# Two evaluation layers on Trainium2: a ring of 12 raw tiles, one buffer of sums, and another order of pair kinds

**Profiler page.** How to read it: one execution, slowest core, us unless ns; L and a number is a source line. 1 busy time by engine, 2 the same in 40 slices (tenths; PEclk the granted TensorE clock), 3 DMA queues, 4 the chain that set the end, 5 groups by cost and what they waited for, 6 DMA issues and landing times.

```text
span 114.4 us, 1407 instructions
## 1 busy us (share of the span) xinstructions
PE 110.7 (97%) x515; PEld 89.1 (78%) x515; DVE 102.7 (90%) x128; ACT 70.9 (62%) x69; POOL 14.1 (12%) x29
## 2 busy tenths in 40 slices
PE   5999999999999999999999999999999999999982
PEld 2588888888888888888888888888888888788950
DVE  0579799999999999999999999999999999995861
ACT  4446776789689934999906999790770997000000
POOL 2000000000006000023000027993000000000000
PEclk9999999999999999999999999999999999999999
DMA  3999999999989999999999999999880000000000
GB/s 92 310 345 407 424 424 416 412 412 416 412 263 423 297 267 282 369 417 401 229 275 405 416 405 180 240 330 376 315 356 7 0 0 0 0 0 6 0 0 1
DMA packets 7438, 29.53 MB, mean 258 GB/s; under 512 B 1264, under 2 KB 1272, under 8 KB 7432
## 3 DMA queue, kind: packets, MB, share of 16 engines
q1 hardware_dynamic: 6056, 26.22, 58.5%
q0 software_dynamic: 1376, 3.23, 15.0%
HBM read 29.45 MB, written 0.00 MB: 257 GB/s over the span
## 4 chain that ended last, share of the span: by engine, by line
PE 91%; DMA 3%; DVE 2%; issue 1%; ACT 0%; SPq 0%; DVEq 0%
PE acc L438 53%; PE p L484 6%; PE p L483 6%; PE p L482 6%; PE acc L483 5%; PE acc L484 5%; PE acc L482 5%; PE acc L536 4%; DMA raw<-packed 3%; DVE clipped L407 1%; PE p L571 0%; ACT high L266 0%; DVE clipped L410 0%; PE p L553 0%; PE p L546 0%
## 5 line engine op out<-in xcount | busy, mean ns | idle before, releaser
L266 ACT ACTIVATE high<-raw 128x1280 fp32r<-128x1280 f32 (+3 forms) x45 | 44.8, 1031 | 8.3 <-DMA raw<-packed 8.2
L311 DVE TENSOR_TENSOR low<-raw,high 128x1280 fp32r<-128x1280 f32 (+3 forms) x33 | 30.6, 961 | 2.1 <-ACT high L266 1.6
L292 ACT ACTIVATE sums_high<-sums 128x1280 fp32r<-128x1280 f32 x16 | 20.2, 1272 | 16.1 <-DVE sums L336 14.4
L438 PE MATMUL acc<-high 128*128 128x512 f32 (+1 forms) x90 | 27.9, 392 | 0.1
L438 PE MATMUL acc<-high,low 128*128 128x512 f32 (+1 forms) x90 | 27.4, 385 | 0.0
L438 PE MATMUL acc<-low,high 128*128 128x512 f32 (+1 forms) x90 | 26.5, 384 | 0.0
L374 DVE TENSOR_TENSOR sums_low<-sums,sums_high 128x1280 fp32r<-128x1280 f32 x16 | 23.1, 1482 | 0.0
L438 PEld LDWEIGHTS acc<-high 128*128 128x128 f32 x90 | 16.8, 191 | 4.6 <-DVE high L356 0.6
L438 PEld LDWEIGHTS acc<-high,low 128*128 128x128 f32 x90 | 16.9, 190 | 3.4
L438 PEld LDWEIGHTS acc<-low,high 128*128 128x128 f32 x90 | 16.6, 188 | 3.4
L384 DVE TENSOR_TENSOR low<-raw,high 128x2560 fp32r<-128x2560 f32 x5 | 13.9, 2820 | 0.0
(11 more groups left out here) (78 smaller groups left out, 112.4 us busy)
## 6 DMA issues: line engine op xcount, KB each, us to landing
raw<-packed SPq DMA_DIRECT2D x38, 640.0 KB, 9.2
low<-packed POOLq DMA_DIRECT2D x6, 512.0 KB, 9.2
raw<-packed SPq DMA_DIRECT2D x2, 384.0 KB, 4.3
raw<-packed SPq DMA_DIRECT2D x2, 256.0 KB, 4.1
w_sb<-w1t POOLq DMA_DIRECT2D x1, 64.0 KB, 7.6
w_diag<-w2t POOLq DMA_DIRECT2D x4, 4.0 KB, 6.5
w_diag<-w3t POOLq DMA_DIRECT2D x4, 0.1 KB, 6.5
b_col<-b POOLq DMA_DIRECT2D x4, 0.1 KB, 6.5
```

The lines of the kernel that those rows point to most:

```text
L266: nc.scalar.activation(high[:, s, cols], raw[:, s, cols], ACT.Copy).then_inc(high_ready, 1)
L292: nc.scalar.activation(sums_high[:, b, cols], sums[:, b, cols], ACT.Copy).then_inc(sums_high_ready, 1)
L311: nc.vector.tensor_tensor(low[:, s, cols], raw[:, s, cols], high[:, s, cols].bitcast(f32), ALU.subtract).then_inc(low_ready, 1)
L438: return nc.tensor.matmul(acc[side * HB + hb][:, cols], w[:, s, hb * P:(hb + 1) * P], x[:, s, start + cols.start:start + cols.stop], start ...
```

**Timings so far.**

| what | value |
|---|---|
| time, median of 3 | 116.34 us |
| profiled execution, time / span | 116.15 us / 114.4 us |
| TensorE busy | 110.7 us, 97% |
| VectorE busy | 102.7 us, 90% |
| ScalarE busy | 70.9 us, 62% |
| GpSimd busy | 14.1 us, 12% |
| granted TensorE clock, mean | 0.999 |
| DMA traffic | 29.53 MB, 258 GB/s over the span |

**Task.**

```python
wh = clip(white_features @ W_ft.T, 0, 1)      # 512x5120 @ 5120x256
bh = clip(black_features @ W_ft.T, 0, 1)      # 512x5120 @ 5120x256
x = relu(concatenate([wh, bh], axis=1) @ W1.T + b1)   # 512x512 @ 512x32
x = relu(x @ W2.T + b2)                               # 32x32
y = (x @ W3.T + b3) * side_to_move[:, None]           # 512x1
```

**Change tried.** The raw tiles get a ring of 12, the rounded ones keep 8. To make room, the sums have one buffer instead of two (their split parts keep two), and the buffers of the end (`clipped`, `u2`, `shared`) lie in the sums and in the raw ring. `PAIRS` is another string: 9 S instead of 8, 5 D instead of 3, 6 C instead of 9, and the last S is now the pair just before the last one. The small parameters are loaded by GpSimd four at a time behind each D pair's transfers, instead of all at once after tile 16 has been used.

```diff
 RING = 8
-TURNS = KT // RING
+RAW_RING = 12
-PAIRS = "CCCCSCCSDSSDSCDSSSCC"
+PAIRS = "CCCCSCSDSDSDSSDSDSSC"
-PARAMS_AFTER = 2 * RING
+PARAMS_AT_ONCE = 4
...
-        raw_flat = sb("raw", [P, RING * ROW])
+        raw_flat = sb("raw", [P, RAW_RING * ROW])
-        sums = sb("sums", [P, SUM_BUFS, SUMS])
+        sums = sb("sums", [P, SUMS])
...
+        clipped = sums[:, 0:GROUPS * BATCH].rearrange("p (g n) -> p g n", g=GROUPS)
+        u2 = sums[:, GROUPS * BATCH:SUMS]
+        spare = (KT - RAW_RING) % RAW_RING * ROW
+        shared = raw_flat[:, spare:spare + GROUPS * BATCH].rearrange("p (g n) -> p g n", g=GROUPS)
...
-            for t in range(RING, KT):
-                sync.wait_ge(low_ready, split_through(t - RING))
-                if transferred(t - RING):
-                    sync.wait_ge(negated, transfers_through(t - RING))
-                sync.dma_start(raw[:, t % RING, :], packed_v[:, t, :]).then_inc(raw_loaded[t % RING], 16)
+            for t in range(RAW_RING, KT):
+                sync.wait_ge(low_ready, split_through(t - RAW_RING))
+                if transferred(t - RAW_RING):
+                    sync.wait_ge(negated, transfers_through(t - RAW_RING))
+                sync.dma_start(raw[:, t % RAW_RING, :], packed_v[:, t, :]).then_inc(raw_loaded[t % RAW_RING], 16)
...
             for t in range(RING, KT):
                 if transferred(t):
                     gpsimd.wait_ge(negated, transfers_through(t))
                     gpsimd.dma_start(low[:, t % RING, BOTH], packed_v[:, t, BOTH],
                                      accum_op=ALU.add).then_inc(raw_added[t % RING], 16)
-            gpsimd.wait_ge(tile_used, PARAMS_AFTER)
-            for dst, src in param_loads:
-                gpsimd.dma_start(dst, src).then_inc(params_loaded, 16)
+                    if t % 2 == 1:
+                        for dst, src in param_loads[behind:behind + PARAMS_AT_ONCE]:
+                            gpsimd.dma_start(dst, src).then_inc(params_loaded, 16)
+                        behind += PARAMS_AT_ONCE
...
             def make_sums(k):
+                if k > 0:
+                    dve.wait_ge(sums_low_ready, k * len(SUM_PARTS))
...
+            dve.wait_ge(sums_low_ready, len(SEVENS) * len(SUM_PARTS))
+            dve.wait_ge(low_ready, split_through(KT - 1))
             dve.wait_ge(sevens_done, 1)
             dve.wait_ge(p1_copied, 1)
             nc.vector.tensor_tensor(u2[:, :], p6[:, :], shared[:, 1, :], ALU.subtract).then_inc(shared_made, 1)
...
             pe.wait_ge(low_ready, split_through(KT - 1))
-            pe.wait_ge(params_loaded, PARAMS)
             for g in range(GROUPS - 1):
                 grouped(g, acc[g]).then_inc(group_done, 1)
             pe.wait_ge(shared_made, GROUPS + 1)
             for cols, bank in last_halves:
                 grouped(GROUPS - 1, bank, cols, first=True).then_inc(group_done, 1)
+            pe.wait_ge(params_loaded, PARAMS)
             for g in range(GROUPS):
                 last = layer1(g)
```

More of the change, by code:

```diff
@@ L123, in feature_net_kernel @@
     ACT = mybir.ActivationFunctionType
-    assert KT % RING == 0 and RING % 2 == 0 and SEVENS[0] >= RING // 2 and SEVENS[-1] < LAST - 1
+    assert KT % RING == 0 and RING % 2 == 0 and RAW_RING % 2 == 0 and RAW_RING >= RING
+    assert SEVENS[0] >= RING // 2 and SEVENS[-1] < LAST and len(SEVENS) >= SUM_BUFS
     packed_v = packed.rearrange("(p t) n -> p t n", t=KT)
@@ L138, in sem @@
             return ctx.enter_context(nc.semaphore(name))
-        raw_flat = sb("raw", [P, RING * ROW])
-        raw = raw_flat[:, :].rearrange("p (s n) -> p s n", s=RING)
+        raw_flat = sb("raw", [P, RAW_RING * ROW])
+        raw = raw_flat[:, :].rearrange("p (s n) -> p s n", s=RAW_RING)
         high = sb("high", [P, RING, ROW], f32r)
         low = sb("low", [P, RING, ROW], f32r)
-        sums = sb("sums", [P, SUM_BUFS, SUMS])
+        sums = sb("sums", [P, SUMS])
         sums_high = sb("sums_high", [P, SUM_BUFS, SUMS], f32r)
@@ L147, in feature_net_kernel @@
         zeros = sb("zeros", [P, BATCH], bf16)
-        clipped = sb("clipped", [P, GROUPS, BATCH])
-        shared = sb("shared", [P, GROUPS, BATCH])
-        u2 = sb("u2", [P, BATCH])
+        clipped = sums[:, 0:GROUPS * BATCH].rearrange("p (g n) -> p g n", g=GROUPS)
+        u2 = sums[:, GROUPS * BATCH:SUMS]
+        spare = (KT - RAW_RING) % RAW_RING * ROW
+        shared = raw_flat[:, spare:spare + GROUPS * BATCH].rearrange("p (g n) -> p g n", g=GROUPS)
         w1_sb = sb("w1_sb", [P, GROUPS, L])
@@ L175, in feature_net_kernel @@
         piece_loaded = [[sem(f"piece_loaded{t}_{i}") for i in range(len(a))] for t, a in enumerate(ARRIVALS)]
-        raw_loaded = [sem(f"raw_loaded{s}") for s in range(RING)]
+        raw_loaded = [sem(f"raw_loaded{s}") for s in range(RAW_RING)]
         high_ready = sem("high_ready")
@@ L204, in loaded @@
         def loaded(t):
-            turn, s = divmod(t, RING)
+            turn, s = divmod(t, RAW_RING)
             return (turn if s < len(ARRIVALS) else turn + 1) * 16
@@ L223, in _ @@
                     sync.dma_start(raw[:, s, cols], packed_v[:, s, cols]).then_inc(piece_loaded[s][i], 16)
-            for s in range(len(ARRIVALS), RING):
+            for s in range(len(ARRIVALS), RAW_RING):
                 sync.dma_start(raw[:, s, :], packed_v[:, s, :]).then_inc(raw_loaded[s], 16)
-            for t in range(RING, KT):
-                sync.wait_ge(low_ready, split_through(t - RING))
-                if transferred(t - RING):
-                    sync.wait_ge(negated, transfers_through(t - RING))
-                sync.dma_start(raw[:, t % RING, :], packed_v[:, t, :]).then_inc(raw_loaded[t % RING], 16)
+            for t in range(RAW_RING, KT):
[3 more added lines that the diff above has]
+                sync.dma_start(raw[:, t % RAW_RING, :], packed_v[:, t, :]).then_inc(raw_loaded[t % RAW_RING], 16)
             sync.wait_ge(row_done, 1)
@@ L245, in feature_net_kernel @@
         PARAMS = 16 * len(param_loads)
+        assert PARAMS_AT_ONCE * PAIRS.count("D") >= len(param_loads)
         @block.gpsimd
@@ L253, in _ @@
             gpsimd.wait_ge(consts_set, 3)
+            behind = 0
             for t in range(RING, KT):
@@ L258, in _, with split_high @@
                                      accum_op=ALU.add).then_inc(raw_added[t % RING], 16)
-            gpsimd.wait_ge(tile_used, PARAMS_AFTER)
-            for dst, src in param_loads:
-                gpsimd.dma_start(dst, src).then_inc(params_loaded, 16)
+                    if t % 2 == 1:
+                        for dst, src in param_loads[behind:behind + PARAMS_AT_ONCE]:
+                            gpsimd.dma_start(dst, src).then_inc(params_loaded, 16)
+                        behind += PARAMS_AT_ONCE
         @block.scalar
         def _(act):
-            def split_high(s, cols):
-                nc.scalar.activation(high[:, s, cols], raw[:, s, cols], ACT.Copy).then_inc(high_ready, 1)
+            def split_high(t, cols):
+                nc.scalar.activation(high[:, t % RING, cols], raw[:, t % RAW_RING, cols],
+                                     ACT.Copy).then_inc(high_ready, 1)
             for s in range(RING):
@@ L275, in split_pair @@
                 for t in (2 * p, 2 * p + 1):
-                    s = t % RING
-                    act.wait_ge(raw_loaded[s], loaded(t))
+                    act.wait_ge(raw_loaded[t % RAW_RING], loaded(t))
                     act.wait_ge(tile_used, t - RING + 1)
                     if transferred(t):
-                        nc.scalar.activation(low[:, s, BOTH], raw[:, s, BOTH], ACT.Copy,
+                        nc.scalar.activation(low[:, t % RING, BOTH], raw[:, t % RAW_RING, BOTH], ACT.Copy,
                                              scale=-1.0).then_inc(negated, 1)
-                    split_high(s, columns(t))
+                    split_high(t, columns(t))
             def split_sums(k):
@@ L291, in split_sums @@
                     act.wait_ge(sum_made, k * SUM_STEPS + made)
-                    nc.scalar.activation(sums_high[:, b, cols], sums[:, b, cols],
+                    nc.scalar.activation(sums_high[:, b, cols], sums[:, cols],
                                          ACT.Copy).then_inc(sums_high_ready, 1)
@@ L309, in _, with split_low @@
         def _(dve):
-            def split_low(s, cols):
-                nc.vector.tensor_tensor(low[:, s, cols], raw[:, s, cols], high[:, s, cols].bitcast(f32),
+            def split_low(t, cols):
+                s = t % RING
+                nc.vector.tensor_tensor(low[:, s, cols], raw[:, t % RAW_RING, cols], high[:, s, cols].bitcast(f32),
                                         ALU.subtract).then_inc(low_ready, 1)
             def make_sums(k):
-                b = k % SUM_BUFS
-                u = 2 * SEVENS[k] % RING
+                u = 2 * SEVENS[k] % RAW_RING
                 v = u + 1
                 def step(cols, in0, in1, op):
-                    dst = sums[:, b, cols]
```

(31 more changed lines are left out.)

**Outcome.** Slower: a run takes 2.6% more time than it did.

The changed kernel takes 119.34 us (median of 4 runs, 118.96 to 120.32) against 116.31 us (4 runs, 116.04 to 116.6) for the kernel before, in the same session: ratio 1.0257, 95% interval 1.0209 to 1.0305. It is slower by 3.0 us. The profiled execution took 119.61 us with a span of 117.8 us, where the kernel before had 114.4.

The account below looks back on a forecast made before the run. TensorE bounded the kernel before; now transfers decide: four accumulating ones add 11.3 us, VectorE's last split ends at 103.8, the end comes at 112.1 against 110.3, 1.8 us later, somewhat less taken: 117.4 us, range 115.6 to 119.6.

Parts of the forecast that it names:

- 3 matmuls, 0.68 us: On TensorE: one more pair in 7 products takes away 3 matmuls, 0.68 us, all that the change can give.
- VectorE's work grow by 0.6 us: One S and two D more, three C fewer: work to the last split grows about 0.6 us, to about 101.
- under 2 us to spare: On VectorE: it has less than 2 us to spare before it holds TensorE.
- four more accumulating transfers, 2.8 us each: On the DMA engines: they add 11.3 us; last tile near 96, pair 18 near 93, VectorE's last split at 103.8.
- The bottleneck: The transfers decide: raw loads 66.9 us and accumulating ones 17.2, together 84 us without a gap until about 85.
- ScalarE's order, a D pair ahead of the sums: ScalarE waits for a D pair's tiles ahead of the sums, which may add to the delay; no size given.
- 8.3 us from the last split to the last clip: At the end: five combinations of 0.7 us, three adds with clips at 1.14, two halves at 0.73, to about 112.1.
- 1.8 was predicted: At the kernel's end: finish at about 112.1 us where the kernel before was at 110.3, 1.8 us later.
- 0.7 us off its own sum: On the transfers: somewhat less than 1.8 us later was taken, as small transfers may overlap better.

**Why the prediction was right on the direction and too low on the size.**

The main cause: four accumulating transfers, for the D pairs 7 and 9 of the new string (pairs and tiles counted from 0), hold all the DMA engines for some 2.6 us each, and a raw tile queued beside them (tile 23) lands 22.18 us after its issue, at 53.9 us. ScalarE, which takes instructions in program order, waits for it ahead of pair 10's sums, and VectorE waits 3.56 us for those. With these transfers cut to an eighth of their size (the low parts then lack most of their raw part, so it is a test of time alone), and everything else kept, tile 23 landed at 44.3 us, VectorE had no such wait, and the kernel took 115.86 us instead of 119.34. A time of 117.4 us was predicted, with a range of 115.6 to 119.6.

- The prediction had TensorE lose 3 matmuls, 0.68 us, as all that the change can give. The size came out, the reason is not shown. With the four small transfers the kernel was 0.5% faster than before (0.5 us, interval 0.3% to 0.7%). But there VectorE set the end: its last split ended at 101.2 and the last clip at 109.57, 8.4 us later and without a wait between, against 110.26 before. In the changed kernel nothing of this gain is left, since TensorE waits for VectorE at the last pair.
- It had VectorE's work grow by 0.6 us, to a last split at about 101 if it never waits. Held: with the four small transfers that split ended at 101.2. The warning that VectorE has under 2 us to spare held too: a wait of 3.56 us went through, and the split ended at 105.15.
- It had four more accumulating transfers, 2.8 us each, make the last tile land near 96 and pair 18 near 93, and delay VectorE there. This is the step that failed. The landings were not far off: the last tile landed at 94.3 and pair 18's second tile at 91.2, as the four cost less than was added for them (the two queues hold the engines 8.6 us longer than before, not 11.3). But VectorE started on pair 18 at 94.30 right behind pair 17, with nothing to wait for. The wait was in the middle: from 31.7 to 53.9 us the engines were as full as before (share 1.04) but moved 319 GB/s instead of 416, and the sum had no term for a wait there. The bottleneck was the right one; the place, and with it the size, was not.
- It had ScalarE's order, a D pair ahead of the sums, perhaps add to the delay. It was no addition but the path by which the lateness arrived. With pair 10's sums taken ahead of the D pair 11 the kernel took 119.75 us: TensorE waited 1.28 and 1.18 us for pair 11's accumulating transfers, and VectorE 2.69 us at pair 15, where the order was left as it was.
- It had 8.3 us from the last split to the last clip. Held: 105.15 to 113.52, 8.4 us. In the kernel before, two direct pairs stood between the last S pair and this chain, so that the combinations were done ahead of TensorE's last products; now they follow the last split directly, and each microsecond by which it is late is a microsecond of the end. The last clip came at 113.52 instead of 110.26, 3.3 us later, where 1.8 was predicted: 1.35 of the difference is the last split (105.15 against 103.8).
- It then took 0.7 us off its own sum, as small transfers may overlap better. No row stood behind this, and it went the wrong way.

The measured 119.34 us lies 0.3 us below the upper end of the range, and no row was given for that end: that the range held is in part luck.

The Trainium skill's page "Collectives: The Full Stack", in the section "The bandwidth ceiling: the fold count and why AG ≠ RS ≠ AR", says of the adding transfers of a ReduceScatter that they are slow for their two source reads and not for the addition, and so run at about half the rate of a copy. The ratio is alike here: in the changed kernel ten accumulating transfers of 0.524 MB, with the small parameters, hold the engines for 0.227 x 117.8 = 26.7 us, at most 2.7 us each, and at 416 GB/s such a transfer would take 1.26 us plain, a factor of 2.1. That the second read is the reason is shown by no run here. The Trainium skill's page "DMA: Bandwidth & Descriptors", section "Issuing engines are not separate DMA queues", has transfers of different issuing engines interleave on the same 16 engines; by that rule a transfer of GpSimd delays a load of SyncE, as tile 23's 22.18 us show.

What stays open: whether the same five D pairs placed further apart, or later, would bring the 0.5 us; whether taking the sums first behind every D pair would; and what the new string costs with the old ring of 8. None of these was tried. With pair 9 made direct the waits were gone and tile 23 landed at 48.5 us, but at 117.72 us the kernel was still slower than before by 1.1% (0.9% to 1.4%): VectorE then has 2.2 us more to do than in the changed kernel, and its last split ended at 103.35.

**What to carry to other kernels.**

Moving work from an engine to accumulating transfers spends, by these traces, about 2.1 times the DMA time of plain bytes; where the DMA engines are already full, as here from 8 us on, compare needed and landed time tile by tile and not the totals at the end. An engine that takes a prefetched item ahead of work that others wait for can turn a late transfer into a stall of all of them; here taking the sums first at one pair only moved the stall, while the transfers were what was short. A deeper ring of buffers brought nothing here, where the engines were full: with the old string the ring of 12 took 116.61 us against 116.39, and the requests only stood in line longer.

**What the runs showed of the hardware that was not expected.**

The median time from issue to landing of a raw tile rose from 9.2 us in the kernel before to 15.5 with the ring of 12 and the old string, and to 19.3 with the new string, while the rate without accumulating transfers stayed at about 415 GB/s. The pages of the three kernels, in this order, the last with its accumulating transfers:

```profile
raw<-packed SPq DMA_DIRECT2D x38, 640.0 KB, 9.2
...
raw<-packed SPq DMA_DIRECT2D x38, 640.0 KB, 15.5
...
raw<-packed SPq DMA_DIRECT2D x38, 640.0 KB, 19.3
low<-packed POOLq DMA_DIRECT2D x10, 512.0 KB, 10.9
```

An accumulating transfer landed ahead of raw tiles that had been asked for before it: in the changed kernel the first was issued at 31.2 us and landed at 40.0, while a raw tile issued at 24.4 landed at 43.7. The two queues share the engines, and a transfer does not wait for all that the other queue has been asked for before.
